# Second part of the t values moved from the fourth segment to beside the third guard, in a masked-attention kernel

### What does this kernel compute?

```python
Wh, We = item_embs @ W, entity_embs @ W
scores = (Wh @ a1)[:, None] + (We @ a2)[None, :]     # s of the row + t of the entity
e = where(scores > 0, scores, 0.2 * scores)
e = where(adj > 0, e, -9e15)
attention = softmax(e, axis=1)
h = elu(attention @ entity_embs + item_embs)
out = layernorm(item_embs + h)
```

### What does the change do?

`find_t`, one call with three blocks among the codes of the fourth segment (at tile 22), is split: its first block (16 tiles) is made before the code of tile 10, in the third segment; its second (16 tiles) and third (6 tiles) after the fold of the third segment's maximum and before the third guard, followed by the least of them (`find_least_t`). TensorE spreads this least right after the third guard's own spread, in the same PSUM slot (second bank), and VectorE reads it and makes the second part's columns (`keep_min`, `find_w`) after the third code of the fourth segment, where before they stood beside the fourth guard. VectorE takes the next four steps of its list, the codes of tiles 27 to 30, before the fourth guard instead of after it. The load of the entities' second part goes from SyncE's queue, where it waited for the second piece of `adj`, to GpSimd's queue behind the third piece. The piece of tiles 30 to 34 is cut at 32.

```diff
--- before.py
+++ after.py
@@ -25,12 +25,14 @@
 ON_ACT = [0.57, 0.92, 0.9, 0.7, 0.68, 0.42]
 LEADS = [1, 3, 4, 6, 5]
 FOLD_EARLY = [0, 0, 0, 1, 1, 0, 0, 0, 0]
+AHEAD = [0, 0, 0, 4, 0, 0]
+MIN_AT = [None, 2]
 ROW_TILES = [4, 4, 5, 6, 2, 1]
 T_TILES = [0, 27]
-T_AT = [0, 22]
+T_AT = [[], [10, 17, 17]]
 T_BLOCK = 16
-CUTS = [14, 18, 21, 23, 25, 28, 43, 51, 59, 60, 61, 64]
-ENT_AFTER_PIECE = [0, 1]
+CUTS = [14, 18, 21, 23, 25, 28, 32, 43, 51, 59, 60, 61, 64]
+ENT_AFTER_PIECE = [0, 2]
 BANK = 512
 Z_SLOTS = 3
 RING = 8
@@ -219,7 +221,8 @@
 
         def t_products(q):
             return t_scratch(q).rearrange("p (k f) -> p k f", f=F)
-        SCRATCH = [1] + [(s + 1) % 2 for q in range(1, PARTS) for s in [FIRST.index(T_TILES[q]) - 1]]
+        SCRATCH = [1] + [(SEG[T_AT[q][0]] + 1) % 2 for q in range(1, PARTS)]
+        assert all(SEG[at - 1] == SEG[T_AT[q][0]] for q in range(1, PARTS) for at in T_AT[q])
         ENT_AT = S % 2
         ent_parts = t_products(ENT_AT)[:, 0:CHUNK]
         w_in = den_sb[0:F, 2 * P:2 * P + F]
@@ -358,6 +361,8 @@
                     engine.wait_ge(guard_step, GUARD_STEPS * q + 1)
                 elif kind == BETA:
                     engine.wait_ge(beta_row_made, q + 1)
+                    if q in MIN_AT:
+                        engine.wait_ge(min_kept, MIN_AT.index(q) + 1)
                 elif kind == SUMS:
                     engine.wait_ge(sums_kept, q + 1)
                 elif kind == ENT:
@@ -381,16 +386,8 @@
         @block.sync
         def _(sp):
             sp.dma_start(w_in, W).then_inc(small_in[0], 16)
-            def load_ent(part):
-                tiles = slice(T_PARTS[part], T_PARTS[part + 1])
-                sp.dma_start(ent_sb[:, tiles], ent[:, tiles]).then_inc(ent_in[part], 16)
-
-            load_ent(0)
+            sp.dma_start(ent_sb[:, T_PARTS[0]:T_PARTS[1]], ent[:, T_PARTS[0]:T_PARTS[1]]).then_inc(ent_in[0], 16)
             sp.dma_start(x_sb[:], x.rearrange("(p b) f -> p b f", b=RB)).then_inc(x_in, 16)
-
-            for part in range(1, PARTS):
-                sp.wait_ge(adj_in[ENT_AFTER_PIECE[part]], 16)
-                load_ent(part)
 
             for s in WITH_ROW:
                 first = FIRST[s] + ROW_TILES[s] + COPIES[s]
@@ -422,6 +419,10 @@
             for q, (at, end) in enumerate(PIECES):
                 c, i = at // CHUNK, at % CHUNK
                 pool.dma_start(mask[:, at:end, :], adj[c, :, i:i + end - at, :]).then_inc(adj_in[q], 16)
+                for part in range(1, PARTS):
+                    if q == ENT_AFTER_PIECE[part]:
+                        tiles = slice(T_PARTS[part], T_PARTS[part + 1])
+                        pool.dma_start(ent_sb[:, tiles], ent[:, tiles]).then_inc(ent_in[part], 16)
             def copy_rows(s):
 
                 pool.wait_ge(beta_row_made, s + 1)
@@ -583,9 +584,14 @@
 
             def spread_min(part, slot):
 
+                bank = 1 if part else 0
                 pe.wait_ge(t_step, T_STEPS[part + 1])
-                pe.matmul(z[:, slot, 0, 0:P], part_min[:, part:part + 1].broadcast_to([P, P]), ident[:],
-                          start=True, stop=True, is_transpose=True).then_inc(min_spread, 1)
+                mm = pe.matmul(z[:, slot, bank, 0:P], part_min[:, part:part + 1].broadcast_to([P, P]), ident[:],
+                               start=True, stop=True, is_transpose=True)
+                if part:
+                    mm = pe.matmul(z[:, slot, bank, P:BANK], score_weights[0:1, :], beta_row[0:1, 0, P:BANK],
+                                   start=False, stop=True, skip_group_check=True)
+                mm.then_inc(min_spread, 1)
 
             spread_min(0, 1)
 
@@ -602,9 +608,6 @@
                           ).then_inc(ent_summed, 1)
 
             def turn_largest(s, slot):
-                if s + 1 < S and T_PART_OF[s + 1] > T_PART_OF[s]:
-                    spread_min(T_PART_OF[s + 1], slot)
-                    pe.wait_ge(min_kept, T_PART_OF[s + 1] + 1)
                 pe.wait_ge(largest_folded, s + 1)
                 for b in range(RB):
                     mm = pe.matmul(scores(slot)[:, b * P:(b + 1) * P], largest[:, s % 2, 0, b * P:(b + 1) * P],
@@ -619,6 +622,9 @@
                                    beta[:, s, b:b + 1].broadcast_to([P, P // 4]), ident_bf[:],
                                    start=(b % CB == 0), stop=(b % CB == CB - 1))
                 mm.then_inc(beta_spread, 1)
+                for part in range(1, PARTS):
+                    if s == MIN_AT[part]:
+                        spread_min(part, slot)
 
             def by_row(k):
                 return k < FIRST[SEG[k]] + ROW_TILES[SEG[k]]
@@ -822,28 +828,33 @@
             nc.vector.tensor_copy(wa_1[:], aux[:, F:2 * F]).then_inc(wa_made, 1)
             dve.wait_ge(wa_made, 1)
 
-            def find_t(part):
-
-                steps = T_STEPS[part]
-                dve.wait_ge(ent_in[part], 16)
-                for at, end in T_BLOCKS[part]:
-                    products = t_products(SCRATCH[part])[:, 0:end - at]
-                    if steps > T_STEPS[part]:
-                        dve.wait_ge(t_step, steps)
-                    nc.vector.tensor_tensor(products, ent_sb[:, at:end],
-                                            wa_2[:].rearrange("p (o f) -> p o f", o=1).broadcast_to([P, end - at, F]),
-                                            ALU.mult).then_inc(t_step, 1)
-                    dve.wait_ge(t_step, steps + 1)
-                    nc.vector.tensor_reduce(t_raw[:, at:end], products, AX_X, ALU.add).then_inc(t_step, 1)
-                    steps += 2
-                dve.wait_ge(t_step, steps)
+            def find_t_block(part, block):
+
+                at, end = T_BLOCKS[part][block]
+                steps = T_STEPS[part] + 2 * block
+                products = t_products(SCRATCH[part])[:, 0:end - at]
+                if block == 0:
+                    dve.wait_ge(ent_in[part], 16)
+                    if part > 0:
+                        dve.wait_ge(largest_turned, SEG[T_AT[part][0]])
+                else:
+                    dve.wait_ge(t_step, steps)
+                nc.vector.tensor_tensor(products, ent_sb[:, at:end],
+                                        wa_2[:].rearrange("p (o f) -> p o f", o=1).broadcast_to([P, end - at, F]),
+                                        ALU.mult).then_inc(t_step, 1)
+                dve.wait_ge(t_step, steps + 1)
+                nc.vector.tensor_reduce(t_raw[:, at:end], products, AX_X, ALU.add).then_inc(t_step, 1)
+
+            def find_least_t(part):
+
+                dve.wait_ge(t_step, T_STEPS[part] + 2 * len(T_BLOCKS[part]))
                 nc.vector.tensor_reduce(part_min[:, part:part + 1], t_raw[:, T_PARTS[part]:T_PARTS[part + 1]], AX_X, ALU.min
                                         ).then_inc(t_step, 1)
 
             def keep_min(part, slot):
 
                 dve.wait_ge(min_spread, part + 1)
-                nc.vector.tensor_reduce(t_min[:, part:part + 1], z[:, slot, 0, 0:P], AX_X, ALU.min).then_inc(min_kept, 1)
+                nc.vector.tensor_reduce(t_min[:, part:part + 1], z[:, slot, 1 if part else 0, 0:P], AX_X, ALU.min).then_inc(min_kept, 1)
 
             def find_w(part):
 
@@ -869,7 +880,9 @@
                 nc.vector.scalar_tensor_tensor(out=t_2[:, tiles], in0=t_raw[:, tiles], scalar=ALPHA, in1=w_col[:, tiles],
                                                op0=ALU.mult, op1=ALU.subtract).then_inc(t_ready, 1)
 
-            find_t(0)
+            for block in range(len(T_BLOCKS[0])):
+                find_t_block(0, block)
+            find_least_t(0)
 
             dve.wait_ge(x_in, 16)
             nc.vector.tensor_tensor(s_products, x_sb[:], wa_1[:].rearrange("p (o f) -> p o f", o=1).broadcast_to([P, RB, F]),
@@ -931,8 +944,6 @@
                 then(nc.vector.scalar_tensor_tensor(out=guard_b[:], in0=guard_q[:], scalar=ALPHA, in1=guard_a[:],
                                                     op0=ALU.mult, op1=ALU.max))
                 nc.vector.tensor_scalar(beta[:, s, :], guard_b[:], -1.0 / STRETCH, None, ALU.mult).then_inc(beta_made, 1)
-                if s + 1 < S and T_PART_OF[s + 1] > T_PART_OF[s]:
-                    find_w(T_PART_OF[s + 1])
 
             def sum_entities():
                 dve.wait_ge(ent_summed, 1)
@@ -964,19 +975,25 @@
             for s in range(S):
                 pairs_in = (SEGMENTS[s] + 1) // 2
                 taken_pairs = 1
-                next_part = T_PART_OF[s + 1] if s + 1 < S and T_PART_OF[s + 1] > T_PART_OF[s] else None
+                t_blocks = [(at, q, block) for q in range(1, PARTS) for block, at in enumerate(T_AT[q])]
                 for i, k in enumerate(range(FIRST[s], FIRST[s + 1])):
-                    if next_part is not None and k == T_AT[next_part]:
-                        steps_to_guard.append((find_t, (next_part,)))
+                    steps_to_guard += [(find_t_block, (q, block)) for at, q, block in t_blocks if at == k > FIRST[s]]
```

(12 more changed lines are left out.)

### Where does the old version spend its time?

The page is one execution under the profiler, slowest core; times in us unless marked ns, Lnnn a source line. Parts: engine busy times, 40 slices in busy tenths (PEclk is TensorE's granted clock), DMA queues, the critical chain, the costliest instruction groups (busy, mean ns, idle before and its releaser), DMA issues.

```text
span 187.3 us, 3439 instructions; the slowest of 8 cores (184.9 to 187.3 us)
## 1 busy us (share of the span) xinstructions
PE 145.8 (78%) x1053; PEld 42.2 (23%) x1053; DVE 136.7 (73%) x266; ACT 133.6 (71%) x138; POOL 38.4 (21%) x62
## 2 busy tenths in 40 slices
PE   1404352699879977997998989989999999999800
PEld 0103201212312232222321222232223222223300
DVE  3398666675598979996899698942526449899493
ACT  3001562686899779997889979899998998883240
POOL 7996000200000000000000020000188952600000
PEclk9999999999999999999999999999999999999985
DMA  3999999999999999999999997001079999940001
GB/s 39 222 185 167 191 264 179 171 174 172 172 171 182 178 184 156 172 176 169 174 171 180 151 147 255 10 5 10 0 297 197 193 198 203 185 82 3 0 2 56
DMA packets 7020, 27.37 MB, mean 146 GB/s; under 512 B 1026, under 2 KB 1114, under 8 KB 5978
## 3 DMA queue, kind: packets, MB, share of 16 engines
q0 software_dynamic: 6048, 24.38, 72.2%
q1 hardware_dynamic: 810, 2.76, 5.7%
q10 hardware_dynamic: 144, 0.00, 0.0%
HBM read 36.49 MB, written 0.26 MB: 196 GB/s over the span
## 4 chain that ended last, share of the span: by engine, by line
PE 46%; DVE 23%; issue 13%; DMA 12%; ACT 2%; DVEq 1%; another core or an unknown queue 1%; POOL 1%; ACTq 0%; POOLq 0%
PE acc L667 21%; DMA mask<-adj 12%; PE z L640 12%; DVE largest L905 7%; PE acc_den L682 6%; DVE mask L889 4%; PE z L610 2%; PE z L652 2%; DVE t_raw L837 2%; DVE largest L833 2%; DVE probs L947 2%; PE acc_den L699 2%; DVE largest L913 1%; DVE t_max L925 1%
## 5 line engine op out<-in xcount | busy, mean ns | idle before, releaser
L474 ACT ACTIVATE z<-s_row,t 128x1024 f32<-128x1024 f32 x45 | 50.2, 1115 | 8.5 <-DVE t_max L925 5.7
L667 PE MATMUL acc<-probs,ent_sb 128*32 128x512 f32 x400 | 51.3, 618 | 0.0
L481 ACT ACTIVATE probs<-z,t 128x1024 f32<-128x1024 f32 x38 | 41.3, 1104 | 5.6 <-PE z L652 4.1
L640 PE MATMUL z<-mask,score_weights 128*128 128x512 bf16 x130 | 37.8, 397 | 4.7 <-ACT z L474 4.2
L889 DVE TENSOR_SCALAR mask<-mask,w_col 128x1024 bf16<-128x1024 bf16 x65 | 28.7, 488 | 6.7 <-DMA mask<-adj 6.5
L905 DVE TENSOR_TENSOR largest<-largest,mask 128x2048 bf16<-128x2048 bf16 (+1 forms) x23 | 26.5, 1152 | 0.6 <-DVE mask L889 0.3
L682 PE MATMUL acc_den<-probs,pick 128*6 128x512 f32 x168 | 22.7, 596 | 0.0
L947 DVE SCALAR_TENSOR_TENSOR probs<-s_row,t_neg,z 128x1024 f32<-128x1024 f32 x12 | 15.3, 1278 | 7.2 <-PE z L640 7.2
L640 PEld LDWEIGHTS z<-mask,score_weights 128*128 128x128 bf16 x130 | 9.4, 99 | 37.7 <-issue 33.9
L947 DVE SCALAR_TENSOR_TENSOR mask<-s_row,t_neg,z 128x1024 f32<-128x1024 f32 x8 | 10.1, 1279 | 9.6 <-PE z L640 9.5
L484 ACT ACTIVATE probs<-probs,t_col 128x1024 f32<-128x1024 f32 x12 | 13.7, 1144 | 4.3 <-DVE probs L947 4.2
(11 more groups left out here) (117 smaller groups left out, 131.9 us busy)
## 6 DMA issues: line engine op xcount, KB each, us to landing
mask<-adj POOLq DMA_DIRECT2D x9, 512.0 KB, 45.1
mask<-adj POOLq DMA_DIRECT2D x4, 1024.0 KB, 59.4
mask<-mask POOLq DMA_DIRECT2D x8, 512.0 KB, 5.4
mask<-adj POOLq DMA_DIRECT2D x3, 1280.0 KB, 66.1
mask<-probs POOLq DMA_DIRECT2D x6, 512.0 KB, 7.5
mask<-adj POOLq DMA_DIRECT2D x10, 256.0 KB, 59.0
mask<-adj POOLq DMA_DIRECT2D x2, 768.0 KB, 57.3
ent_sb<-ent SPq DMA_DIRECT2D x1, 1216.0 KB, 11.8
```

Of the source, the lines that this page charges most:

```text
L474: nc.scalar.activation(scores(u % Z_SLOTS), s8_row[:], ACT.Relu, bias=t_8[:, k:k + 1]).then_inc(relu_made, 1)
L481: ins = nc.scalar.activation(probs_of(k), scores(slot), ACT.Exp, bias=t_2[:, k:k + 1])
L640: mm = pe.matmul(z[:, slot, half], score_weights[:], mask[:, k, half_cols(half)], start=not BY_ACT[k], stop=True, skip_group_check=True)
L667: mm = pe.matmul(acc[half * F + at:half * F + at + F // 2, :], ent_sb[:, k, at:at + F // 2], probs_of(k)[:, half_cols(half)], start=(k == ...
```

### What were the times without the change?

| What | Value |
|---|---|
| median of 3 executions | 188.07 us (187.96 to 188.28) |
| profiled execution | 188.88 us, span of its slowest core 187.3 us |
| spans of the 8 cores | 184.9 to 187.3 us |
| TensorE busy | 145.8 us (78%) |
| VectorE busy | 136.7 us (73%) |
| ScalarE busy | 133.6 us (71%) |
| GpSimd busy | 38.4 us (21%) |

### What happened to the run time?

Change in run time: +0.5%.

The changed kernel takes 189.32 us (8 runs, 188.94 to 190.3) against 188.25 us for the kernel before (8 runs beside it): ratio 1.005, interval 1.0026 to 1.0074. It is slower, by about 1 us.

What follows compares the result with a forecast made beforehand. TensorE, nearly without pause from 37 to 122 us, and the `adj` transfers at the sixth guard were taken to bound the kernel. Of 2.2 us less 0.4 us, 0 to 0.5 us remains: 188.07 - 0.3 = 187.8 us, between 186.9 and 188.7.

Steps and rivals of the forecast that it cites:

- TensorE's waits at the fourth and fifth guard go: VectorE reaches the fourth guard earlier, so TensorE's waits at both guards, up to 1.1 us each, 2.2 us, should go.
- a loss at the third: At the third guard, t's blocks pass VectorE's 3.73 us gap by 0.1 to 0.5 us; some 0.4 us is lost.
- the sixth guard swallows that: Sixth guard's codes wait for `adj` until 115.30 us, TensorE's turn stays at 122.33 us; most of the gain is lost.
- behind it everything runs as before: Behind the sixth guard's turn, 65 us run at TensorE's pace as before.
- The price of the two t blocks with their least: Before the third guard: blocks two and three with their least take about 2.65 + 1.22 + 0.19 = 4.1 us on VectorE.
- TensorE was to wait longer at the sixth guard's turn: At TensorE's turn at 122.33 us, where it already waits 0.37 us, an earlier TensorE only waits longer.
- The strongest way to slower: Third and fourth guards held back over 1 us each, ScalarE can't catch up: 188.8 us; chance of slower overall 0.22.

### Why was the prediction wrong?

The forecast was 187.8 us, no change or slightly faster, from three steps: TensorE's waits at the fourth and fifth guard go (about 1.8 us after a loss at the third), the sixth guard swallows that because it hangs on the transfers of `adj`, and behind it everything runs as before. The kernel came out at 189.32 against 188.25 us, 0.5% slower. The third step failed. Of the first, half failed too, which its total hides.

**The main cause.** The added time lies behind the sixth guard, in code that the change doesn't touch: from that guard's reduce (VectorE's `t_max<-z`) to the copy of the denominators 50.56 us became 51.93 us in the mean of eight cores, while the guard itself came 0.16 us earlier. One multiply of VectorE (128x512, by `scale`) took 2.07 us instead of 0.68 us, held up by GpSimd's add of entity tiles beside it. The next exponential of VectorE came late, ScalarE waited 1.6 us for it (0.5 us before), and TensorE, which had had no such wait, waited 1.1 to 1.3 us. With only the load of the entities' second part back on SyncE's queue the multiply took 0.68 us, the stretch 50.68 us, and the kernel 0.9985 of the time before (0.9952 to 1.0018). With one GpSimd add left out of the changed kernel the stretch was 50.80 us and the time 0.9993 (0.9966 to 1.0021). The kernel before with only the load moved to GpSimd's queue and the piece of tiles 30 to 34 cut took 1.009 (1.005 to 1.013), with a slow multiply on every core.

The Trainium skill, in "SBUF — State Buffer", section "Who interferes with whom", says that VectorE and GpSimd share a pair of ports as an exclusive lock, that a VectorE instruction with two inputs in SBUF contends with a GpSimd instruction that reads SBUF, and that the order of issue decides who blocks. The runs here agree that one blocks the other: the multiply has two such inputs and takes 0.68 us or 2.07 us, and 0.68 us again when the add is left out. Its order can't be read off the logged starts: the multiply is logged ahead of the add in both kernels, by 0.45 us where it was not held up and by 0.32 us where it was.

**How a load issued at 3.8 us reaches a multiply at 158 us.** With the load on GpSimd's queue, GpSimd's third transfer of exponentials in the last segment was issued 15.9 us behind the sixth guard's reduce instead of 15.5 us. Core 0 of the kernel before, then of the changed one (their sixth guards at 123.05 and 122.26 us):

```profile
138.55 0.57 POOL L443 DMA_DIRECT2D mask<-mask  x1 [0.56 <-ACT mask L481]
```

```profile
138.13 0.57 POOL L444 DMA_DIRECT2D mask<-mask  x1 [0.92 <-ACT mask L482]
```

The row names ScalarE, but ScalarE was not later: on core 0 GpSimd's wait for it ended 14.98 us behind the guard before and 14.99 us after. From there to the issue GpSimd took 0.52 us on all cores of the four kernels that have the load on SyncE's queue, and 0.86 to 0.89 us on all cores of the three that have it on GpSimd's. Later accumulations and the adds tied to them then ran later (the tenth add at 31.43 instead of 31.29 us on core 0). A small VectorE operation beside that add ended 0.13 us later, core 0 before and changed:

```profile
154.87 0.68 DVE L1027 TENSOR_SCALAR den_seg<-no_edge 128x8 f32<-128x8 f32 x1
```

```profile
154.09 0.81 DVE L1044 TENSOR_SCALAR den_seg<-no_edge 128x8 f32<-128x8 f32 x1
```

So the multiply met the eleventh add 0.32 us ahead of its logged start instead of 0.45 us. Why the third issue takes 0.35 us more is not settled, and that the shift alone is enough was not shown: two small copies that were put in front of the multiply in the kernel before, to shift it, clashed with the add themselves. They lost as much, though (1.66 us for two copies of 128x8, 1.0087 of the time before), with the queues untouched.

**The guards.** The total held and its parts did not. The third guard moved from 48.68 to 48.90 us in the mean of eight cores (0.1 to 0.5 us were foreseen), and the fifth from 88.89 to 87.15 us, 1.7 us for the 1.8 us of the sum. The price of the two t blocks with their least, forecast as 4.1 us, was 4.15 us on the slowest core (46.07 to 50.22 us). But of the 2.2 us of waits that were to go, TensorE's 1.14 us ahead of the fourth guard's turn went, and the 1.10 us ahead of the fifth stayed (1.11 us), since VectorE, now early, stood still for `adj` in between: 3.6 us from the fourth to the fifth guard, where it had not waited before. What filled the sum was not in the forecast: the second guard came 0.8 us earlier, as it also does with the load moved and t left in place (31.05 against 31.72 us), so that it comes with the moved load. With the load back on SyncE's queue the second guard is at 31.89 us and the fifth gains 1.2 us, not 1.7. That the total matched is partly luck.

**The sixth guard.** Its time held: it moved from 121.94 to 121.78 us. In the profiles of all seven kernels the fifth guard lay between 87.15 and 89.48 us and the sixth between 121.8 and 122.2 us. Between 20 and 122 us VectorE waited 5.3 us for `adj` before and 8.6 us after, in the mean of eight cores. The way there was another than foreseen, though. TensorE was to wait longer at the sixth guard's turn; it waited 0.05 us there instead of 0.20 us. It lost its lead on the way, waiting 1.5 instead of 0.5 us for ScalarE, which itself waited 2.6 instead of 1.2 us for VectorE's part of the exponentials, as VectorE stood still for `adj` (3.0 instead of 1.4 us; all from the fifth guard to the sixth, in the mean of eight cores).

**The strongest way to slower** was named as third and fourth guard held back, so that TensorE comes late to the sixth: 188.8 us. The number was near and the reason wrong; the fourth guard was 2.1 us earlier. GpSimd was missing from the account: the moved load was weighed only for when its bytes land, not for what it does to the engine whose queue it joined.

### What carries over to other kernels?

A moved transfer also moves its queue's engine. Before forecasting "the rest runs as before", look at where VectorE and GpSimd start work within a few tenths of a microsecond of each other, and at how long VectorE may be late there before TensorE waits: here a shift of 0.13 us went with a loss of 1.4 us. When a kernel slows in a part that nobody edited, align both traces at the last common event (here the sixth guard's reduce) and compare the longest duration of each line, not only its waits: a blocked instruction is logged as a long one.

A gain ahead of a point that hangs on transfers is lost there: of 1.7 us at the fifth guard 0.2 us was left at the sixth. Check the last such point before adding up the waits that go. And when a sum comes out right, check its terms: here one wait of the two stayed, and a gain that nobody had forecast stood in for it.

### What did the runs show of the hardware that was not expected?

- A VectorE multiply of 128x512 f32 with both inputs in SBUF took 0.68 us or 1.86 to 2.10 us beside a GpSimd add of 128x320 f32. One core of the kernel before with only the load moved had values between, 1.56 and 1.00 us.
- Even tiny operations are caught. Of two copies of 128x8 beside such an add the first took 1.59 to 1.67 us, logged 0.37 to 0.44 us ahead of it. A 128x8 scaling that started inside the tenth add took 0.60 to 0.91 us, and on one core, where it started just ahead of the add, 1.31 us. All of them, on every core of every profile, ended 0.04 us behind the logged end of the add.
- Beside the eleventh add the multiply was not held up on any core where it started 0.45 to 0.53 us ahead of the add's logged start (24 cores of three kernels). On 15 cores of two others it started 0.23 to 0.36 us ahead and was held up. So an instruction can be logged first and still lose, and a tenth of a microsecond decides.
- That lead is no general measure. Beside the twelfth add, which follows the eleventh closely and is logged as 1.42 to 1.51 us long instead of 1.18 us, a multiply that started 0.14 to 0.35 us ahead was not held up (32 cores of four kernels). With the eleventh add left out, the last one was logged as 1.2 us, and the multiply 0.1 us ahead of it took 1.86 us.
